# Reordering ScalarE in the scan steps and interleaving query products with the block-inverse levels in a decoder kernel

### Which function is being tuned?

```
def step(Sst, inp):
    q_t, k_t, v_t, a_t, b_t = inp
    Sst = Sst * a_t[..., None, None]
    kv = jnp.einsum('bhd,bhde->bhe', k_t, Sst)
    delta = (v_t - kv) * b_t[..., None]
    Sst = Sst + jnp.einsum('bhd,bhe->bhde', k_t, delta)
    o_t = jnp.einsum('bhd,bhde->bhe', q_t, Sst) * scale
    return (Sst, o_t)
...
o = rms_norm(o) * o_norm_w * jax.nn.silu(gate)
return o.reshape(b, s, H * DV) @ Wo
```

### What was edited?

On ScalarE, `out_T(s-1)` moves ahead of the square of unit s in each scan step, and the transposing copy into `blk_tt` moves there from VectorE (it waits for the elimination and for `gate_out(7)`, and stands ahead of `head_eg`). In levels, the silu of key unit 0 moves behind the first of the two level 2 copies. On TensorE, `post_cum` moves from step 7 to the end of step 6 (behind `out_proj(5)`). The query products 5, 6 and 7 move from between into levels: 5 behind level 1, 6 behind the first half of level 2, 7 behind the second half; `k_proj(kb, 0)` moves behind product 6. Level 1 now waits for `att_mult(4)`, the second half of level 2 for `att_mult(5)`, the third level for `att_mult(6)` and `att_mult(7)`. On VectorE, `att_mult(5)` moves behind the level 1 copies, 6 and 7 behind the two level 2 copies. The 18 gate operations move from the end of step 7 to the end of step 6.

```diff
@@ TensorE, step @@
+                if old and last_key:
+                    pe.wait_ge(*after("ogT_ok", b, NU, s - 1))
+                    post_cum(b - 1)
                 if key and s >= NU - 2:
                     q_proj(kb, s - NU + 2)
...
-                elif s == 7:
-                    post_cum(b - 1)
@@ TensorE, qk_gram @@
-                if n >= 3:
+                if n >= 6:
+                    pe.wait_ge(*after("l1_ok", kb, 2, n - 6))
+                    pe.wait_ge(*after("l1_vok", kb, 2, n - 6))
+                elif n >= 3:
                     pe.wait_ge(*after("at_ok", kb, NU, n - 3))
@@ TensorE, between @@
-                for n in range(3, NU):
+                for n in range(3, 5):
                     qk_gram(kb, n)
@@ TensorE, levels @@
-                pe.wait_ge(*after("at_ok", b, NU, NU - 1))
+                pe.wait_ge(*after("at_ok", b, NU, 4))
...
                 level1(b, 0)
                 level1(b, 1)
+                qk_gram(b, 5)
                 if b >= 1:
                     post_aT(b - 1)
+                pe.wait_ge(sm["tt_back"], b * 64 + 64)
+                level2(b, 0)
+                qk_gram(b, 6)
                 if key:
                     k_proj(kb, 0)
-                pe.wait_ge(sm["tt_back"], b * 64 + 64)
-                level2(b, 0)
+                pe.wait_ge(*after("at_ok", b, NU, 5))
                 level2(b, 1)
+                qk_gram(b, 7)
                 if key:
                     k_transpose(kb, 0)
...
                 for i in range(2):
+                    pe.wait_ge(*after("at_ok", b, NU, 6 + i))
                     for k in range(8):
                         low = lower(i, k)
@@ ScalarE, step @@
+                if scan and s >= 1:
+                    out_T(b, s - 1)
                 if scan:
                     act.wait_ge(*after("o_ok", b, NU, s))
                     if s >= 2:
                         act.wait_ge(*after("hp_ps", b, NU, s - 2))
                     A(ogT[:, s % 2], o_sb[:, s % 2], ACT.Square).then_inc(sm["o_sq"], 1)
-                if scan and s >= 1:
-                    out_T(b, s - 1)
@@ ScalarE, between @@
+                act.wait_ge(sm["t_ok"], kb + 1)
+                if old:
+                    act.wait_ge(*after("og_ok", b, NU, NU - 1))
+                copy(blk_tt, blk_t[:, :, :].rearrange("p i c -> p c i"), sm["tt_ok"])
                 if nxt:
                     head_eg(kb + 1)
@@ ScalarE, levels @@
-                if key:
-                    k_silu(kb, 0)
                 for half in range(2):
+                    if key and half:
+                        k_silu(kb, 0)
                     act.wait_ge(*after("l2_ps", b, 2, half))
@@ VectorE, step @@
-                if nxt and s == NU - 1:
+                if nxt and last_key:
                     for i in range(GATE_Z, GATE_OPS):
                         gate_op(kb + 1, i)
@@ VectorE, between @@
-                dve.tensor_copy(blk_tt, blk_t[:, :, :].rearrange("p i c -> p c i")).then_inc(sm["tt_ok"], 1)
...
-                for n in range(3, NU):
+                for n in range(3, 5):
                     att_mult(kb, n)
@@ VectorE, levels @@
+                att_mult(b, 5)
                 for half in range(2):
                     dve.wait_ge(*after("l2_ps", b, 2, half))
...
                     last.then_inc(sm["l2_vok"], 1)
+                    att_mult(b, 6 + half)
```

### What does the profiler show before the change?

The page is one execution under the profiler, slowest core; times in us unless marked ns, Lnnn a source line. Parts: engine busy times, 40 slices in busy tenths (PEclk is TensorE's granted clock), DMA queues, the critical chain, the costliest instruction groups (busy, mean ns, idle before and its releaser), DMA issues.

```text
span 784.5 us, 14705 instructions
## 1 busy us (share of the span) xinstructions
PE 625.6 (80%) x5445; PEld 507.3 (65%) x5445; DVE 484.3 (62%) x1823; ACT 374.9 (48%) x609; POOL 292.4 (37%) x251
## 2 busy tenths in 40 slices
PE   3888889999998899988988998888779836319950
PEld 1466767887776788767767886767767723216740
DVE  4648835885894588867946887668267541412224
ACT  2725347776454676753446675543234313004323
POOL 2465014542451455327113452452022250042772
PEclk9999979999997999998979999989699977558985
DMA  7302400003032000020400000105004400003244
GB/s 252 115 6 64 98 6 2 1 1 68 1 81 36 2 1 15 2 54 30 101 17 1 15 1 12 44 17 116 3 1 148 108 8 0 13 15 72 19 71 118
DMA packets 77422, 34.01 MB, mean 43 GB/s; under 512 B 49520, under 2 KB 72889, under 8 KB 77224
## 3 DMA queue, kind: packets, MB, share of 16 engines
q1 hardware_dynamic: 73384, 30.89, 15.2%
q0 software_dynamic: 3968, 2.20, 2.0%
HBM read 20.04 MB, written 14.40 MB: 44 GB/s over the span
## 4 chain that ended last, share of the span: by engine, by line
PE 41%; DVE 21%; issue 17%; ACT 9%; POOL 9%; DMA 3%; SPq 0%; POOLq 0%; ACTq 0%; DVEq 0%
PE ps L608 12%; POOL slots L523 4%; PE ps L573 4%; PE ps L650 3%; DVE uo L1572 3%; PE ps L947 3%; DVE uo L1583 2%; DVE vv L1564 2%; PE ps L673 2%; PE ps L1020 2%; ACT L1183 2%; PE ps L760 2%; PE ps L831 2%; POOL y_rows L558 2%; DVE prod L1698 2%
## 5 line engine op out<-in xcount | busy, mean ns | idle before, releaser
L414 POOL TENSOR_TENSOR of<-oss,mhalf 128x4 f32<-128x4 f32 x32 | 32.4, 1014 | 128.2 <-DVE oss L1609 127.9
L436 POOL TENSOR_TENSOR kn<-kn,ekb 128x512 f32<-128x512 f32 x24 | 24.9, 1048 | 146.5 <-DVE ekb L1546 78.7
L414 POOL TENSOR_TENSOR st<-st,mhalf 128x4 f32<-128x4 f32 x20 | 21.9, 1093 | 105.0 <-DVE st L1805 77.9
L1147 ACT ACTIVATE uo<-ps 128x512 f32<-128x512 f32 x56 | 33.4, 597 | 46.4 <-PE ps L608 46.2
L1698 DVE TENSOR_TENSOR prod<-kn,blk_t 128x126 f32<-128x126 f32 (+35 forms) x244 | 53.5, 258 | 1.6 <-DMA kn<-n_blocks 1.6
L1572 DVE SCALAR_TENSOR_TENSOR uo<-uo,of,gate_sb 128x128 f32<-128x128 f32 x128 | 49.2, 445 | 4.9 <-POOL of L414 3.4
L443 POOL TENSOR_TENSOR att<-att,br 128x512 f32<-128x512 f32 x32 | 33.5, 1050 | 46.3 <-ACT att L1201 46.3
L1705 DVE TENSOR_TENSOR blk_t<-blk_t,prod 128x126 f32<-128x126 f32 (+35 forms) x244 | 50.5, 246 | 0.1
L1239 ACT ACTIVATE ogT<-uo 128x512 f32<-128x512 f32 x32 | 20.1, 629 | 58.2 <-DVE uo L1583 51.7
L760 PEld LDWEIGHTS ps<-w_o,ogT 128*128 128x128 f32 x256 | 31.1, 192 | 21.9 <-ACT ogT L1147 21.9
L760 PE MATMUL ps<-w_o,ogT 128*128 128x128 f32 x256 | 35.6, 282 | 10.9 <-ACT ogT L1147 10.9
(11 more groups left out here) (241 smaller groups left out, 1750.8 us busy)
## 6 DMA issues: line engine op xcount, KB each, us to landing
n_blocks<-Nm SPq DMA_DIRECT2D x16, 128.0 KB, 3.0
kn<-n_blocks SPq DMA_DIRECT2D x4, 512.0 KB, 3.4
t_blocks<-blk_t SPq DMA_DIRECT2D x4, 512.0 KB, 2.6
tt_blocks<-gate_sb SPq DMA_DIRECT2D x4, 512.0 KB, 2.8
TT<-tt_blocks SPq DMA_DIRECT2D x16, 128.0 KB, 3.6
Nm<-in_L_ffn_w SPq DMA_DIRECT2D x1, 2048.0 KB, 9.2
kn<-in_L_ffn_w SPq DMA_DIRECT2D x8, 256.0 KB, 4.6
uo<-t_blocks SPq DMA_DIRECT2D x12, 128.0 KB, 2.7
```

The costliest lines, as they stand in the source:

```text
L414: pool.tensor_tensor(out_ap, in_ap, mhalf[:, 0:n], ALU.pow).then_inc(done, 1)
L1147: A(out_ap, in_ap, ACT.Copy).then_inc(done, 1)
```

### How long did it take before?

| what | us |
|---|---|
| median of 3 runs | 786.85 (786.04 to 788.35) |
| the profiled execution's own time | 786.58 |
| its span, first to last instruction | 784.5 |
| PE busy | 625.6 |
| DVE busy | 484.3 |
| ACT busy | 374.9 |
| POOL busy | 292.4 |

### Did it help?

Change in run time: -2.5%.

The changed kernel takes 767.1 us (median of 4 runs, 764.6 to 769.2) against 787.6 for the kernel before in the same comparison: ratio 0.975, 95% interval 0.9722 to 0.9778. In a later comparison it stood at 0.9738 (0.97 to 0.9775). The forecast was 771.2 in a range of 763 to 780. About 20 us were gained where 15.6 were forecast, and they did not all come from where the prediction put them.

What follows compares the result with a forecast made beforehand. No single engine was taken as the bound (PE 41% of the chain, DVE 21%, issue 17%). Terms 9.8 - 3.4 + 0.5 + 1.2 + 2.8 + 2.9 + 1.8 = 15.6 us saved gave 771.2 against the median, range 763 to 780.

Steps and rivals of the forecast that it cites:

- Start of level 1: Level 1 would wait for the later of block loads and `att_mult(4)`, saving 9.8 us over the four entries.
- The estimate of 1.2 us for the copy: Transposing copy on ScalarE, behind the elimination: 1.2 us on an idle engine, costing nothing up to 2.6 us.
- Longer levels: Level 1 to third level, now holding products 5 to 7: 3.4 us lost over the four entries.
- The remaining gap: PE's unnamed stop in level 2, read as late code: to shrink to about 0.8 us, 1.7 in entry 3.
- the clock falls earlier: Rival, 7%: PE idles before level 1, its clock falls, levels cost 15.5 us more; if low beyond, 787 to 795.
- the clock stays high: Rival, 10%: PE holds 2.4 GHz in third level, `decay` and `k_proj`; 11.4 us at most, likely half: 765.
- signs of being wrong: Level 1 waiting for something new, sums waiting over 0.3 us for the square with keys, or clock near 0.5 from level 1.
- The rule on code: Skill's rule that instruction block crossings are mostly hidden; by it level 2's gap stays whole: rival, 15%, 775.9 us.
- Copy before square: ScalarE's order in scan steps: 0 gained in steps with keys, 1.8 us of PE's copy waits saved in b = 3.
- Step 7: `post_cum` and gates in step 6: 0.5 us saved in b = 1, 2.8 in b = 2, 2.9 in b = 3 including a copy wait.
- gates until 341.8 ... where it was 348.1: VectorE in b = 1: gates behind `out_norm(6)`, then remaining work and sums end at 347.6 instead of 348.1, gaining 0.5 us.

Runs made afterwards that it cites:

- dense2: Kernel after plus 16 unit matmuls that nothing reads, behind product 4, where PE waits for the block loads: 757.13 us, ratio 0.9656 to the kernel before.
- u_prod: Kernel after with products 5 to 7, their multiplications and waits, `k_proj` and the silu back in their old places: 775.47 us, 0.9852 of the kernel before.
- u_step7: Kernel after with `post_cum` and the gate operations back in step 7: 766.05 us, ratio 0.9746 to the kernel before.

### Why was the prediction right, and where it was not?

*Start of level 1.* Forecast 9.8 saved, 7.6 by the profile, entry by entry 1.3, 1.6, 2.6, 2.2. It follows the loads in entries 0, 1 and 3, as predicted. The estimate of 1.2 us for the copy, from ScalarE's contiguous copies, was the mis-sized term: 2.03. My reasoning that it is free up to 2.6 us failed in a detail: the store that it holds back then leaves just ahead of the block loads, and these took 2.27 us to issue. With the copy back on VectorE the stretch takes 27.9 us: the full 9.8 are saved.

*Longer levels.* Forecast 3.4 lost, 8.3 by the profile and 13.8 by the second one. The remaining gap was to be 0.8 to 1.7 us and is 0.4 at most: right in direction, with too little trust in it. The term that was mis-sized is the work of the levels, which the sum took at full clock with level 1 at 2.21 us; entries 0 and 1 ran nearly all of level 1 and product 5 at 0.5. This is the rival "the clock falls earlier", which I had given 7% because entry 2 had shown a short level in spite of it. Its premise was right, its end mostly not: the clock was back before the third level in all entries of the first profile, and stayed low beyond it in entry 3 of the second.

*Not in the forecast: the third level and decay at 2.4 GHz.* 12.4 us, priced at 11.4 at most as the rival "the clock stays high" with 10% (its own terms, 4 x 1.8 and 3 x 1.5, add up to 11.7). The third level gave 1.6 us an entry and the work behind it some 1.5, also in entry 3, where the rival had nothing. The two clock rivals came true together, and they are two things: dense2 takes the early fall away (41.2 us instead of 48.5) and leaves this stretch as it is (38.3). That the total came out near the forecast was luck, since errors of both signs met: 7.6 - 8.3 + 12.4 = 11.7 against 6.4, of which the ratio of u_prod bears out 8.5 (5 to 12 by its interval). Two of the prediction's own signs of being wrong came up as well: a granted clock near 0.5 from level 1 on, and sums that wait for the square by more than 0.3 us in steps with keys, in seven of them.

*The rule on code.* What the rows show is twelve stops of 1.1 to 2.4 us, each of which ends 2.2 to 2.7 us behind the start of an instruction packet. The Trainium skill ("Runtime: NRT & Kernel Launch", Instruction fetch mechanics) calls the cost of crossing a block of instructions mostly hidden. If these stops are late code, as that distance suggests, it was not hidden in this kernel's levels, with some 200 tiny matmuls in 2 us.

*Copy before square.* Forecast 3.7 in all (1.8 and the waits of 1.2 and 0.7 in b = 0 and 3), measured 5.1. I took it as free in steps with keys; the wait for the square did appear in seven of them, 0.4 to 1.2 us a time, and did not eat the gain. What the sum left out are the copy's waits in steps 6 and 7 of b = 1, 1.2 and 0.7 us in the kernel before; the first of those of b = 2 stood under step 7.

*Step 7.* Forecast 5.5 (0.5, 2.8 and 2.2), measured 0.2. From `scan_tr(6)` to `post_m`, the kernel after beats u_step7 by 1.5 us in b = 2 and 1.2 in b = 3, and loses 0.7 in b = 1 and 1.2 in b = 0. The reading of the bound held: GpSimd's row ends last in b = 1, and from `scan_tr(6)` to its start the kernel before takes 17.91 us and the kernel after 17.42, the 0.5 of the forecast. The step that failed is the price of the moved gates. "gates until 341.8 ... where it was 348.1" puts them into VectorE's idle time before `post_slots`, which the early `post_cum` takes away anyway, and compares with the kernel before alone; against gates left in step 7 they delay the last sums by 2.0 us in b = 1. For b = 0, where no `post_cum` moves, I costed them at nothing; they cost 1.2. And some 1.2 us of the 2.8 in b = 2 belong to the order of copy and square, which brings the start of GpSimd's row from 17.91 to 16.73 us behind `scan_tr(6)` without the step 7 change.

### What carries over to other kernels?

When a move frees time on an engine, ask what the work that it was moved ahead of feeds: 4.1 us of gate operations looked free on VectorE and were a 2 us wait to PE, and through the sums to GpSimd. Read the granted clock beside every idle stretch of TensorE: here 2 us of waiting before a row of small tiles cost about as much again behind it, and matmuls that nobody reads, put into the wait, paid 5 to 7 us in all. Test a bundle part by part, since its halves can cancel: here one edit of the bundle carried nothing, and one ate what its neighbour gained.

### What did the runs show of the hardware?

- A copy of 128x1024 with a transposing pattern took 2.03 us on ScalarE and 1.04 to 1.07 on VectorE. Contiguous 128x512 copies took 0.58 to 0.60 on ScalarE.
- TensorE's clock fell to 0.50 0.6 us into level 1 after an idle wait of 2.2 us (kernel after, entry 1) and stayed at 1.00 after one of 0.5 (dense2). In level 2 of dense2 it stayed at 1.00 through a wait of 1.35 us.
- TensorE's stops without a named wait moved between instructions, and to other entries, with edits elsewhere in its program. All twelve of over 1 us end 2.2 to 2.7 us behind the start of an instruction packet. Where products stand between the small matmuls, two such stops were left in eleven profiles (1.37 and 1.08 us).
- The kernel after spread over 762 to 772 us from execution to execution, and its fast ones have the higher granted clock over the run (0.910 at 762.2 us, 0.892 at 771.9).
